# Two-layer attention and expert kernel: both layers in hand-ordered lists, heads of layer 1 in pairs, layer 0's expert sum split over two engines

### What is the reference?

```python
xn = _layernorm(x, axis=-1)                        # x: (4, 512, 128)
s = _L0_attn_ref(xn, global_token, qkv_w, ...)     # 16 heads of 8, block mask, one global token
g = _silu(_L0_ffn_ref(xn, ...))                    # 8 experts, top 2
x = x + s * g
xn = _layernorm(x, axis=-1)
s = _L1_attn_ref(xn, w_qkv, w_out, rel_bias)       # 16 heads of 64, relative bias
g = _silu(_L1_ffn_ref(xn, ...))                    # 15 experts, top 3, and a shared one
x = x + s * g

# an expert of layer 0: all tokens go through all experts
gu = flat @ gate_up_proj[e] + gate_up_bias[e]      # (tokens, 512)
gate, up = minimum(gu[:, :256], 7), clip(gu[:, 256:], -7, 7)
act = (up + 1) * gate * sigmoid(1.702 * gate)
out += weight[:, e] * (act @ down_proj[e] + down_bias[e])

# a head of layer 1
scores = q @ k.T * 64 ** -0.5 + bias[:, :, h]
z = softmax(scores) @ v
```

### What was edited?

Both layers' lists are written out one operation at a time in a new order; the operations themselves change where the diff says so. Layer 0: the expert units begin beside the projections, and those not yet made (blocks 2 to 7) come one by one between them; the clamp of `up` moves from VectorE to GpSimd; the weighted sum over experts 0 to 6 becomes a product on VectorE and an addition on GpSimd; the projection's bias is a matmul; layer normalisation goes in two parts. Layer 1: heads go in pairs, with one query and one key projection for both, the two heads' scores on rows 0 to 63 and 64 to 127 of the array, one maximum over two banks, and values made pair by pair. The layer 1 expert weights are asked for during layer 0, in two transfers instead of four. The mask table now spans 128 partitions, and those its transfer does not write are set to zero first. The input x and the output have a layout with one run per partition in DRAM.

```diff
 # layer 0: experts
-    def vector_clamp(dve, u):
-        dve.wait_ge(s["up_done"], u + 1)
-        nc.vector.tensor_scalar(up[:, u % 3, :], up[:, u % 3, :], (LIMIT + 1) / 2,
+    def gpsimd_clamp(pool, u):
+        pool.wait_ge(s["up_done"], u + 1)
+        nc.gpsimd.tensor_scalar(up[:, u % 3, :], up[:, u % 3, :], (LIMIT + 1) / 2,
                                 (1 - LIMIT) / 2, ALU.min, ALU.max).then_inc(s["up_ready"], 1)
...
+    def vector_weigh(dve, e):
+        dve.wait_ge(s["down_done"], e + 1)
+        dve.wait_ge(route["cw_ready"], 1)
+        if e >= 1:
+            dve.wait_ge(s["accumulated"], e)
+        nc.vector.tensor_tensor(part[:], outs[e].rearrange("p (t c) -> p t c", t=NT),
+                                cw[:, :, e:e + 1].to_broadcast([P, NT, C]), ALU.mult
+                                ).then_inc(s["weighed"], 1)
+
+    def gpsimd_accumulate(pool, e):
+        pool.wait_ge(s["weighed"], e + 1)
+        if e == 0:
+            pool.wait_ge(route["acc_ready"], 1)
+        else:
+            pool.wait_ge(s["accumulated"], e)
+        nc.gpsimd.tensor_tensor(acc[:], acc[:], part[:], ALU.add).then_inc(s["accumulated"], 1)
...
 # layer 0: TensorE's list (part)
-            for t in steps:
-                quad, i = place(t)
-                if t < STEPS:
-                    att["tensor_maxima"](pe, t)
-                att["tensor_transposed"](pe, t - ROUNDS)
...
+            proj["tensor"](pe, 0, lambda: pe.wait_ge(g["x_low"], 2))
+            tensor_logits(pe)
+            tensor_first_keys(pe)
+            tensor_values(pe)
+            moe["tensor_part"](pe, 0, 0, lambda e: e.wait_ge(proj["used"], 1))
+            keep_busy(nc, k["idle"], bank[:, 0, :], 4)
+            att["tensor_maxima"](pe, 0)
+            proj["tensor_last"](pe)
+            moe["tensor_part"](pe, 0, 1, lambda e: e.wait_ge(proj["used"], 2))
+            att["tensor_maxima"](pe, 1)
+            proj["tensor"](pe, 2, bank_free=lambda e: e.wait_ge(moe["gate_done"], 1))
+            moe["tensor_part"](pe, 1, 1, lambda e: e.wait_ge(proj["used"], 2))
+            att["tensor_maxima"](pe, 2)
...
 # layer 1: attention
-        three_passes(nc, qk, w["qkh"][:, h, :], w["qkl"][:, h, :], xh[:], xl[:],
-                     xl_ready=xl_ready).then_inc(s["qk_made"], 1)
+        three_passes(nc, qs, w["qkh"][:, 2 * p, :], w["qkl"][:, 2 * p, :], xq["h"][:], xq["l"][:],
+                     xl_ready=lambda: pe.wait_ge(xq["lo_ready"], 1)).then_inc(s["q_made"], 1)
...
+        three_passes(nc, kv, w["qkh"][:, 2 * p + 1, :], w["qkl"][:, 2 * p + 1, :], xk["h"][:],
+                     xk["l"][:], xl_ready=lambda: pe.wait_ge(xk["lo_ready"], 2)
+                     ).then_inc(s["k_made"], 1)
...
-        nc.vector.tensor_copy(q2[K, b, :], q1[Q, b, :])
-        nc.vector.scalar_tensor_tensor(q1[K, b, :], qk[Q, 0:OWN], scale, q1[Q, b, :], ALU.mult,
-                                       ALU.subtract)
-        dve.wait_ge(s["k_high"], h + 1)
-        nc.vector.tensor_copy(k1[Q, b, :], k1[K, b, :])
-        nc.vector.tensor_tensor(k2[K, b, :], qk[K], k1[K, b, :], ALU.subtract
-                                ).then_inc(s["qk_split"], 1)
+        nc.vector.scalar_tensor_tensor(ql[:, p % 3, :], qs, scale, qh[:, p % 3, :], ALU.mult,
+                                       ALU.subtract).then_inc(s["q_taken"], 1)
...
+        nc.vector.tensor_tensor(kl[:, p % 3, :], kv, kh[:, p % 3, :], ALU.subtract
+                                ).then_inc(s["k_taken"], 1)
...
-        nc.tensor.matmul(smax[:, i, :], q1[:, h % 3, i * P:(i + 1) * P], k1[:, h % 3, :],
-                         start=True, stop=False)
+        for a in range(2):
+            nc.tensor.matmul(smax[:, a, :], qh[half(a), p % 3, i * P:(i + 1) * P],
+                             kh[half(a), p % 3, :], start=True, stop=False)
...
-        nc.vector.reduce_max(mx[:, h % 2, i:i + 1], smax[:, i, :], AXX
-                             ).then_inc(s["max_taken"], 1)
+        nc.vector.reduce_max(mx[:, p % 2, i, 0:P:D1], smax, AXX).then_inc(s["max_taken"], 1)
...
-            nc.tensor.matmul(ob, k2[:, h % 3, keys], q2[:, h % 3, :], start=True, stop=False)
-            ins = nc.tensor.matmul(ob, k1[:, h % 3, keys], q1[:, h % 3, :], start=False,
-                                   stop=old < 0)
+            passes = ((kh[:, p % 3, keys], qh[:, p % 3, :]), (kh[:, p % 3, keys], ql[:, p % 3, :]),
+                      (kl[:, p % 3, keys], qh[:, p % 3, :]), (k["one_rows16"], rows[:, p % 2, :]))
+            for n, (stat, move) in enumerate(passes):
+                for a in range(2):
+                    ins = nc.tensor.matmul(st[:, a, c % 2 * OWN:(c % 2 + 1) * OWN], stat[half(a)],
+                                           move[half(a)], start=c % 2 == 0 and n == 0, stop=c == 3 and n == 3)
```

More of the change, by code:

```diff
@@ L135, in layer_norm, with tiles @@
     xn = m.sb(f"{tag}_xn", [P, NT, C])
[L136 to L142, removed]
+    s = m.sems(tag, "power_ready stats_ready mv_ready var_ready rstd_ready xn_ready")
+    step = parts[0][1] - parts[0][0]
+    def tiles(r):
+        return slice(parts[r][0], parts[r][-1] + 1, step)
@@ L150, in vector_norm, with vector_variance @@
-    def vector_norm(dve):
-        dve.wait_ge(s["rstd_ready"], 1)
-        for t in order:
+        ins.then_inc(s["mv_ready"], 1)
+    def vector_variance(dve, r):
+        dve.wait_ge(s["mv_ready"], r + 1)
+        nc.vector.tensor_scalar_add(var[:, tiles(r)], mv[:, tiles(r), 1], EPS
+                                    ).then_inc(s["var_ready"], 1)
+    def vector_norm(dve, r):
+        dve.wait_ge(s["rstd_ready"], r + 1)
+        for t in parts[r]:
             nc.vector.tensor_scalar(xn[:, t, :], x[:, t, :], mv[:, t, 0:1], rstd[:, t:t + 1],
@@ L169, in tensor @@
[L169 to L182, removed]
@@ L576, in attention0, with experts0 @@
             "z_ready": s["z_ready"], "exp_done": s["exp_done"], "max_taken": s["max_taken"]}
[L579 to L593, removed]
+def experts0(nc, m, xh, xl, w, gu_split, cw, acc, bank, route, maxima_taken, more, part):
+    inner = (bank[:, 5, :], bank[:, 6, :])
+    outs = [bank[:, 7, :]] * (E0 - 1) + [bank[:, 1, :]]
     upb = m.sb("e0_upb", [P, E0, 2])
@@ L791, in tensor_turn, with scalar_turned, tensor_out_bias @@
             ins.then_inc(g["zt_ready"], 1)
+        def scalar_turned(act):
+            act.wait_ge(g["zt_ready"], 1)
+            nc.scalar.activation(zts[:], zt, ACT.Copy).then_inc(g["zts_ready"], 1)
+        def tensor_out_bias(pe):
+            pe.wait_ge(moe["gate_done"], UNITS0)
+            loaded["rows"](pe)
+            for t in range(NT):
+                nc.tensor.matmul(proj_out[:, t, :], w["ones"], w["proj0_b"], start=t == 0, stop=False)
         def tensor_out(pe):
@@ new lines, in tensor_values, with tensor_bias, scalar_values, scalar_last @@
+        def tensor_values(pe):
+            pe.wait_ge(g["x_low"], 2)
+            pe.wait_ge(proj["w_low"], 1)
+            proj["tensor_values"](pe)
+        def tensor_bias(pe):
+            loaded["rows"](pe)
+            route["tensor_bias"](pe)
+        def scalar_values(act):
+            act.wait_ge(g["preset"], 3)
+            proj["scalar_values"](act)
+        def scalar_last(act):
+            act.wait_ge(g["preset"], 3)
+            proj["scalar_last"](act)
+        def gpsimd_v_zero(pool):
+            nc.gpsimd.memset(v0[:], 0.0).then_inc(g["v_zero"], 1)
@@ L905, in _ @@
[L905 to L923 removed]
+            route["vector_rest"](dve)
@@ L991, in _ @@
+            moe["gpsimd_split"](pool, 0)
             later["tables"](pool)
[L992 to L1001 removed]
@@ new lines, in _, with attention1 @@
+            moe["gpsimd_clamp"](pool, 13)
+            moe["gpsimd_hidden"](pool, 13)
+            moe["gpsimd_accumulate"](pool, 5)
+            moe["gpsimd_clamp"](pool, 14)
+            later["low"](pool, 11)
+            later["low"](pool, 12)
+            moe["gpsimd_hidden"](pool, 14)
+            moe["gpsimd_clamp"](pool, 15)
+            moe["gpsimd_accumulate"](pool, 6)
+            later["low"](pool, 13)
+            later["low"](pool, 14)
+            later["low"](pool, 15)
+def attention1(nc, m, k, xq, xk, w, han, z1, bank, hidden, turned, tables_loaded):
@@ new lines, in attention1 @@
+    row = bank[:, 0, 0:OWN]
+    kv, qs = bank[:, 4, :], bank[:, 5, 0:OWN]
+    o = bank[:, 6, 0:2 * NO * DV].rearrange("p (a t d) -> p a t d", a=2, t=NO)
+    qh = m.sb("a1_qh", [P, 3, OWN], F16)
+    ql = m.sb("a1_ql", [P, 3, OWN], F16)
+    kh = m.sb("a1_kh", [P, 3, S], F16)
+    kl = m.sb("a1_kl", [P, 3, S], F16)
+    mx = m.sb("a1_mx", [P, 2, NO, P], F16)
+    rows = m.sb("a1_rows", [P, 2, OWN], F16)
+    v1 = m.sb("a1_v", [P, NT, H, 2 * D1 + 1], F16)
+    p32 = m.sb("a1_p32", [P, 2, 2, 2, S])
@@ new lines, in scalar_key, with vector_key, tensor_values @@
+    def scalar_key(act, p):
+        act.wait_ge(s["k_made"], p + 1)
+        if p >= 3:
+            act.wait_ge(s["st_ready"], 2 * (p - 2))
```

(200 more changed lines are left out.)

1633 lines of the change are left out of this document (1012 added, 621 removed).

### Where does the old version spend its time?

One profiled execution on the slowest core, in us unless ns is written; L12 is line 12 of the kernel. 1 busy time (PEld: TensorE's weight loads), 2 busy tenths in 40 slices (PEclk: granted clock), 3 DMA queues, 4 the chain that ended last, 5 costly groups with the idle time before them and its releaser, 6 DMA issues. The chain is left out here.

```text
span 227.0 us, 4531 instructions; the slowest of 8 cores (222.8 to 227.0 us)
## 1 busy us (share of the span) xinstructions
PE 192.5 (85%) x1663; PEld 113.9 (50%) x1663; DVE 172.9 (76%) x411; ACT 132.2 (58%) x241; POOL 95.9 (42%) x114
## 2 busy tenths in 40 slices
PE   7499984979797788869878787939999999999991
PEld 2115211323552544346266433526778877877891
DVE  0735688567888878976686759998899999999464
ACT  2124432555676667678652045945788888887930
POOL 7660202135536544563640360340565466546620
PEclk9955558576999999999999999996999999999998
DMA  5957993011111200010000360000000000000000
GB/s 123 317 165 143 207 196 105 2 44 49 46 48 46 72 25 23 26 46 19 8 0 0 108 265 0 1 3 0 3 1 3 0 3 0 3 1 3 1 3 23
DMA packets 11589, 12.11 MB, mean 53 GB/s; under 512 B 616, under 2 KB 9624, under 8 KB 11440
## 3 DMA queue, kind: packets, MB, share of 16 engines
q1 hardware_dynamic: 11424, 11.55, 18.6%
q10 hardware_dynamic: 144, 0.28, 0.3%
HBM read 11.66 MB, written 0.17 MB: 52 GB/s over the span
## 5 line engine op out<-in xcount | busy, mean ns | idle before, releaser
L1139 POOL TENSOR_TENSOR a_pl<-a_p,a_ph 128x1024 f16<-128x1024 f32 (+1 forms) x16 | 33.1, 2067 | 33.5 <-ACT a_ph L1132 33.5
L669 POOL TENSOR_TENSOR e_hid<-e_th,e_up 128x512 f32<-128x512 f32 x15 | 19.8, 1320 | 20.7 <-issue 13.0
L527 ACT ACTIVATE a_pt<-bank 128x1024 f32<-128x1024 f32 (+2 forms) x24 | 21.1, 881 | 10.5 <-PE bank L514 10.4
L1124 ACT ACTIVATE a_p<-bank 128x512 f32<-128x512 f32 x32 | 19.1, 598 | 13.8 <-PE bank L1112 12.9
L1696 POOL TENSOR_TENSOR late_l<-w_late,late_h 128x256 f16<-128x256 f32 x16 | 11.6, 726 | 23.6 <-ACT late_h L1687 23.5
L1081 DVE TENSOR_REDUCE a_mx<-bank 128x1 f16<-128x512 f32 x32 | 20.6, 685 | 0.1
L474 DVE TENSOR_REDUCE a_top<-bank 128x2 f16<-128x384 f32 (+2 forms) x24 | 19.0, 823 | 1.6 <-PE bank L449 1.6
L644 ACT ACTIVATE e_up<-bank,e_upb 128x512 f32<-128x512 f32 x16 | 11.0, 688 | 10.6 <-PE bank L116 10.6
L1132 ACT ACTIVATE a_ph<-a_p 128x1024 f16<-128x1024 f32 x16 | 16.9, 1055 | 0.4
L1112 PE MATMUL bank<-a_q,a_k 128*128 128x256 f16 x64 | 16.9, 280 | 0.0
L1111 PE MATMUL bank<-a_q,a_k 128*128 128x256 f16 x64 | 16.8, 278 | 0.0
(11 more groups left out here) (207 smaller groups left out, 552.1 us busy)
## 6 DMA issues: line engine op xcount, KB each, us to landing
han<-rb_scratch SPq DMA_DIRECT2D x3, 1024.0 KB, 14.3
w_gu<-in_gu SPq DMA_DIRECT2D x8, 256.0 KB, 4.7
w_late<-in_late SPq DMA_DIRECT2D x16, 128.0 KB, 2.1
w_e<-in_e SPq DMA_DIRECT2D x4, 512.0 KB, 7.4
w_down<-in_down SPq DMA_DIRECT2D x1, 1024.0 KB, 10.4
more<-in_more SPq DMA_DIRECT2D x1, 553.0 KB, 6.4
first<-in_first ACTq DMA_DIRECT2D x1, 269.5 KB, 4.5
x<-in_x SPq DMA_DIRECT2D x1, 256.0 KB, 5.4
```

Source lines behind the costliest of these rows:

```text
L527: nc.scalar.activation(pt[:, c % 3, 2 * pair:2 * pair + 2, 0:w], st[:, :, 0:w], ACT.Exp, scale=scale).then_inc(s["exp_done"], 1)
L669: nc.gpsimd.tensor_tensor(hid[:, u % 4, :], th[:, u % 3, :], up[:, u % 3, :], ALU.mult).then_inc(s["hid_done"], 1)
L1124: nc.scalar.activation(p32[:, h % 2, 2 * u:2 * u + 2, :], st[:, u, :].rearrange("p (c n) -> p c n", c=2), ACT.Exp).then_inc(s["exp_done"], 1)
L1139: nc.gpsimd.tensor_tensor(pl[:, h % 2, some], p32[:, h % 2, some], ph[:, h % 2, some], ALU.subtract).then_inc(s["lo_ready"], 1)
```

### How long did it take before?

| | us |
|---|---|
| time, median of 2 runs | 228.71 (227.38 to 230.04) |
| the profiled execution's own time | 228.82 |
| its span on the slowest core (core 7) | 227.0 |
| spans of the 8 cores | 222.8 to 227.0 |
| busy: TensorE | 192.5 (85%) |
| busy: VectorE | 172.9 (76%) |
| busy: ScalarE | 132.2 (58%) |
| busy: GpSimd | 95.9 (42%) |

### Faster or slower?

Faster: a run takes 14.6% less time than it did.

| | before | after |
|---|---|---|
| time, median (runs) | 229.17 us (10) | 195.57 us (11) |
| ratio to before, 95% interval | | 0.854 (0.850 to 0.858) |
| span of the slowest core | 227.0 us | 193.4 us |
| layer 0, to the first statistics of layer 1 | 126.0 us | 107.1 us |
| layer 1, from there | 101.0 us | 86.3 us |

The kernel is 14.6% faster. On the slowest cores (7 before, 6 after) 18.9 us came from layer 0 and 14.7 us from layer 1, where 10 and 7 had been counted, and 2 more for both starts and the seam. Over the eight cores the first statistics of layer 1 start at 121.9 to 126.1 us before (median 123.6) and at 101.9 to 107.1 us after (median 104.2).

What follows compares the result with a forecast made beforehand. TensorE was taken to bound both layers, with VectorE also full in layer 1 and TensorE waiting at a reduced clock in layer 0. 228.7 - 5 - 2 - 10 - 2 = 209.7; predicted 209.5 us, range 196 to 221.

Steps and rivals of the forecast that it cites:

- four terms: Whole kernel: savings of 5 us (layer 1 TensorE), 2 (layer 1 VectorE), 10 (layer 0), 2 (starts and seam).
- layer 0's 10 us: Layer 0: expert matmuls fill TensorE's holes, GpSimd takes VectorE work; 5 us in 22 to 40 us, 5 from 40 to 114.
- the relief of VectorE in layer 1: Layer 1: VectorE loses copies of a_k and a_q and the split by halves, stops being second bound; 2 us.
- Layer 1, TensorE: Layer 1: paired heads' score matmuls overlap on different rows; some 7 us, counted as 5 for many small matmuls' weight loads.
- The two starts and the seam: Both layers' starts and the seam: split normalisations and the bias moved into TensorE give about 2 us.
- The feared turn: GpSimd's in-order list delays hidden tiles, layer 1's half-row matmuls don't overlap (2 us a pair); near 237 us, slower given 0.05.

### Why was the prediction wrong?

The direction was right, and each of the four terms was too small: 195.57 us fell just under the 196 to 221 us that were given. Two steps failed most: layer 0's 10 us, by the largest amount, and the relief of VectorE in layer 1, where 2 us were counted, by the largest factor and with the mechanism read wrongly.

*Main cause.* The change takes matmul time off TensorE, which held layer 1, takes away the waits for VectorE in the first third of layer 1, and keeps TensorE's clock nearly full in layer 0 with VectorE relieved. Layer 1 went from 101.0 to 86.3 us: TensorE's busy time fell by 7.9 us and the rest of its time by 6.8 us. With both heads' scores formed on the same 64 rows the kernel took 211.5 us, 16 us more. Layer 0 went from 126.0 to 107.1 us: idle matmuls alone, added to the old kernel, kept its clock and ended layer 0 7 to 9 us earlier on the cores that held it, and clamps and sum put back on VectorE cost 5.5 us.

*Layer 1, TensorE, forecast 5 us.* A pair of heads was counted at 18,200 columns instead of 20,300 if 64-row matmuls overlap, and 2 of the 7 us that this gives were taken off for many small matmuls with a weight load each. TensorE's busy time fell by 7.9 us, of which up to 1.7 are a stretch of 3.4 us at half clock in the old kernel: the count was right, the discount wrong. The overlap was forecast from layer 0's 32-row matmuls, and it holds for the 64-row ones: 64 of 274 ns in 8.9 us busy, against 12.3 us when both heads lie on the same rows. Without it TensorE would be busy 97.6 us in layer 1, more than the old kernel's 89.1. The Trainium skill, TensorEngine Tiling (Array Packing), "Theoretical Speedup", gives up to 2x for a dimension of 64 or less; the trace agrees, a pair of 256-column matmuls each 0.11 us.

*Layer 1, VectorE's relief, forecast 2 us.* TensorE and VectorE were called both full (68.53 and 68.79 of 75 us), as if VectorE were the second bound throughout. It was not: from 160 to 205 us TensorE is busy 45.00 of 45 us in the old kernel while VectorE is busy 42.93, so there the full VectorE held nobody up. The waiting lies ahead of that: TensorE is idle for 5.5 us between 136 and 160 us, and in layer 1 it waits 4.4 us, in four places, for the subtraction that ends VectorE's split of the keys. The longest of these waits, 2.93 us, stands behind VectorE's work on the expert weights and behind one copy of a_k that took 1.90 us where the other fifteen took 0.29. In the new kernel TensorE's time outside its busy time is 5.1 instead of 11.9 us, and only 0.7 of the 65 us from 117 to 182 us. The long copy ran beside a GpSimd subtraction of 2.12 us; with copies of this kind added to VectorE in the new kernel (two behind each split, 32 in all) they took 278 ns in the median and up to 2,212 ns, and the kernel 211.1 us, but some 11.5 of their 20.4 us were such waiting, which the old kernel had for 1.6 us only. That run therefore does not price the relief; the waits in the old kernel's trace do, for 4.4 of the 6.8 us, and the rest is open. The Trainium skill, SBUF — State Buffer, "SBUF: two separate sides", says that VectorE's 2-port modes and GpSimd share one port pair as an exclusive lock, whichever starts first keeping it for its whole instruction; the durations agree with it.

*Layer 0, order and clock, forecast 10 us together with the 12 us taken off VectorE.* Layer 0 gave 18.9 us, some 15 to 17 of them behind its start. The clock of 0.59 between 22 and 40 us was read as something that filling would cure in that stretch, worth 5 us. It began earlier and went on longer: 0.50 from 12 to 34 us and 0.59 from 37.5 to 50 us, after a wait of 2.66 us for the normalised x. Its price is 7 us by the medians of the cores, and 9 us between two cores that got x at the same time. The move to GpSimd is 5.5 us, about 4 of it the clamps, not the expert sum, which gives 1.3 us with intervals that overlap. These two make 12 to 15 us. They come from different kernels and need not add, and what the new order gives beyond them was not measured.

*The two starts and the seam, forecast 2 us.* Layer 0's first projection starts at 9.67 instead of 13.70 us on the cores shown and 2.4 us earlier by the medians of the cores. At the seam layer 1's first projection follows its first statistics after 4.8 us instead of 6.1, which is a part of layer 1's gain. Together that is 3.7 us where 2 were counted. The earlier start has two sources: x lands 3.1 to 4.5 us after its issue instead of 3.6 to 5.4, with one run a partition, and the normalisation goes in two parts; which of them gives more wasn't tried.

*The feared turn*, a GpSimd list that holds TensorE back and matmuls that don't overlap, 237 us: TensorE waited 2.6 us in two places for GpSimd's hidden tiles, and the matmuls overlap. Its 2 us a pair for the missing overlap was right in size (16 us for 8 pairs); added to the forecast they give 226 us, and for the other 11 of the 237 us no row was given.

### What carries over to other kernels?

Where two engines both look full over a long stretch, cut the stretch into pieces and ask in each which one waits: here the 95% busy VectorE cost nothing for 45 us and held TensorE up in the 24 us ahead of them. A change that relieves both is worth the relief of the first plus the waits on the second, and taking a safety margin off each term underrates it. A half clock should be priced from its first microsecond to its last, with what came ahead of its fall; filling the list with real work did here what idle matmuls did for the old order (without its 22 idle matmuls the new kernel took 0.8 us more, within noise). A start or an end read from one core carries that core's luck with its first transfer, 2.3 us here, so compare the medians of the cores. Before moving an operation to GpSimd, ask which of VectorE's operations will wait for it: here the float16 copies from SBUF to SBUF did, the subtraction that reads PSUM did not.

### What did the runs show of the hardware?

Matmuls on different rows overlap even where they are not neighbours in the program: with four matmuls of one head issued ahead of four of the other, 16 of 256 columns took 0.88 us (140.43 to 141.31), 0.11 us a pair, as when they alternate. The Trainium skill, TensorE: Matmul & The Clock Gate, "The mechanism", has matmuls start and end strictly in program order; in this trace the fifth starts beside the first, and the measurement decides. A matmul over all 128 rows between them does end the overlap: 0.42 us more for each block of two 512-column scores.

A VectorE copy of 64 partitions x 512 float16 takes 278 ns alone and up to 2,212 ns beside GpSimd's subtraction of 2,130 ns, while a VectorE subtraction that reads PSUM keeps its 0.67 us.

The view's clock column reads 1.00 for a time of which the trace has no record of the clock: in the kernel without idle matmuls the 512-column matmuls took 0.63 us up to 13.3 us, under a 1.00 in the column, and the trace's first record stands at 13.3 us; the next ones took 0.38 us.
